# One attention-plus-experts layer on one core: Relu of q and k twice on ScalarE, a router product in packed halves, and the second normalisation moved from ScalarE to VectorE

## The chip, the cores and the metric

The program runs on 1 core of one Trainium2 chip. The metric is the device time in microseconds (us) of one execution; lower is better. The kernel before took 1677.18, 1677.18 and 1680.01 us in three runs, median 1677.18 us.

## What is computed

The input `x` holds G = 32 graphs of N = 512 nodes with D = 256 features, `adj` a 512x512 mask of zeros and ones for each. The layer has two halves, each behind a layer norm without scale and with a residual:

```
xn = layernorm(x)
v, q, k = relu(xn @ W + b) each
att = softmax(q @ k.T * adj - 9e15 * (1 - adj))
x = x + relu(att @ v @ Wo + bo)

t = layernorm(x)
probs = softmax(t @ router_w.T)          # 8 experts
the two largest, scaled to sum 1: combine
x = x + t + sum_e combine[e] * (gelu(t @ w1[e] + b1[e]) @ w2[e] + b2[e])
```

All inputs and the output are float32.

## The kernel before, in words

The program is written engine by engine: TensorE, VectorE (DVE), ScalarE (ACT), GpSimd (POOL) and SyncE (SP) each have a list of instructions in a fixed order, and semaphores tie the lists together. Nothing is scheduled by a tool: an instruction that waits holds up all that stand behind it on its engine.

There are two phases. The first handles the 32 graphs one by one, in `graph(g)` of every engine, from some 30 to some 1015 us; a short tail then finishes the routing of the last two graphs, until the second phase starts at some 1061 us. The second phase runs the eight experts over blocks of 256 routed rows; the change does not touch it.

**Precision.** Most products are made of fp32r operands, each split into a rounded half (`_hi`) and the rest (`_lo`), and take three matmuls (`split3`, lines 880 to 886: hi·hi, hi·lo, lo·hi). The half is made by a copy to fp32r, usually on ScalarE from PSUM, and the rest by a subtraction on VectorE (`lo_of`, lines 570 to 574). Only the router product (line 915) takes plain f32 operands: the profile shows its two matmuls as four records.

**One graph, in TensorE's order** (lines 945 to 1010): scores of graph g into banks 4 to 7 (with the small rank product of graph g-2 in between), v into banks 0 and 1, the transposes of the softmax (L978), the transposes of the next normalised input (L892), attention times v, then q and k of graph g+1 in four units `qk(g+1, 0..3)` into banks 4 to 7. After the third unit stand the transposes of the second normalisation of graph g-1 (`route_in`, L908), after the fourth the router product (`route_logitsT`, L915), then the two halves of the output projection with four small transposes of the logits between them (`route_logits`, L921).

**q and k** (lines 460 to 465 and 602 to 606): ScalarE applies Relu and bias from PSUM into `qk_f`, which shares the memory of `prob`; VectorE copies that to `qk_hi` (L604) and subtracts to make `qk_lo` (L574, `w_hi<-prob,w_hi` in the profile, as `qk_hi` and `qk_lo` lie in the room of the expert weights `w12_hi`, which the trace calls `w_hi`).

**The second normalisation** (of `x1`, the first half's result): VectorE makes the statistics (`stats2`, L578 to L588), GpSimd the root (`root("2")`, L357, and L359), ScalarE applies it (`apply2`, L440 `rows<-x`) into `rows`, from which TensorE transposes it for the router and GpSimd scatters it to DRAM for the experts.

**GpSimd's order in one graph** (lines 390 to 406): six of the eight scatters of graph g-2 (L380), the root of the second normalisation of g-1, the other two scatters, the row numbers (L364, L366), the residual sum `base` (L372), the root of the first normalisation of g+2 (L357), the mask of graph g+1 (`neg_of_mask`, L350).

**VectorE's order in one graph** (lines 716 to 784): products with the mask and row maxima (L724, L729) with steps of the routing of g-2 between them, residuals (L806), rests of v, `slots_out` (L683, which lets the scatters go), rests of the softmax and of the next input, `stats2(g-1)`, `stats1(g+2)`, rests of the attention output (`oT_lo`), the four units of q and k, then `projected(g, 0)` (L797), `route_choose(g-1)` (L622 to L636) and `projected(g, 1)`.

## Time and profile of the kernel before

| what | value |
|---|---|
| median of three runs | 1677.18 us |
| the profiled execution's own time | 1676.97 us |
| its span, first to last instruction | 1675.1 us |
| TensorE (PE) busy | 1445.9 us, 86% |
| VectorE (DVE) busy | 1306.4 us, 78% |
| GpSimd (POOL) busy | 1009.5 us, 60% |
| ScalarE (ACT) busy | 899.3 us, 54% |
| mean granted TensorE clock | 0.973 of full speed |

The busy shares are means over two phases with different limits. The page's slices show TensorE busy 90% or more through the first phase and 80% or more through the second, with a dip of about 60 us between them. One graph repeats with hardly a difference, so that the timeline of a single graph in the middle, read engine by engine, stands for some thirty of them. A busy time of TensorE is not a rate: its matmuls overlap, and the distance between starts tells what one costs.

### The profile page before, as it was taken

What the parts mean: (1) busy time and instruction counts of PE and PEld (TensorE: products, weight loads), DVE (VectorE), ACT (ScalarE), POOL (GpSimd) and SP (SyncE); (2) the same over time, 40 slices, a digit from 0 to 9 for tenths busy, and PEclk for the clock granted to TensorE, in tenths of its full rate; (3) what the DMA queues carried; (4) which work ended last, traced back from release to release, by engine and by line L of the source; (5) the groups of instructions that cost most, each with busy time, mean ns of one, the idle gap of its engine ahead of it and who ended that gap; (6) DMA issues with size and microseconds to landing.
All of it is one profiled execution on the core that took longest, in us unless ns stands there. A gap on an engine that the chain in (4) does not pass through costs nothing. (4 is left out here: it accounts for less than half of the span.)

```text
span 1675.1 us, 38161 instructions
## 1 busy us (share of the span) xinstructions
PE 1445.9 (86%) x9486; PEld 1226.1 (73%) x9487; DVE 1306.4 (78%) x3778; ACT 899.3 (54%) x1922; POOL 1009.5 (60%) x815
## 2 busy tenths in 40 slices
PE   6999999999999999999999993488888888888880
PEld 5877777787787777777876771488777778777770
DVE  6888898898898888888887886377777777777770
ACT  4555555555455455455555544266666666666660
POOL 3245645545546546456455446277877878787785
PEclk9999999999999999999999996699999999999995
DMA  9233343333333333333332222387777777777764
GB/s 307 90 124 120 110 136 114 118 130 113 114 133 109 114 137 106 114 140 107 111 142 99 103 100 78 98 136 129 129 127 127 123 124 130 124 129 127 123 91 47
DMA packets 144924, 202.47 MB, mean 121 GB/s; under 512 B 13220, under 2 KB 102200, under 8 KB 144760
## 3 DMA queue, kind: packets, MB, share of 16 engines
q1 hardware_dynamic: 92608, 127.80, 24.0%
q0 software_dynamic: 52096, 74.11, 23.7%
q10 hardware_dynamic: 184, 0.15, 0.1%
q8 instruction: 14, 0.23, 0.1%
q14 instruction: 22, 0.18, 0.0%
HBM read 111.15 MB, written 90.85 MB: 121 GB/s over the span
## 5 line engine op out<-in xcount | busy, mean ns | idle before, releaser
L1145 POOL DMA_INDIRECT out_rows<-y,token x270 | 465.6, 1724 | 140.7 <-issue 71.6
L380 POOL DMA_INDIRECT rows_dram<-rows,slot x256 | 256.7, 1003 | 434.9 <-DVE slot L683 351.6
L1297 PE MATMUL bank<-xT_hi,now 128*128 128x256 f32 x540 | 163.7, 303 | 94.5 <-DVE xT_lo L1251 93.7
L1183 ACT ACTIVATE h_sb<-bank,b_all 128x256 f32<-128x256 f32 x270 | 113.5, 472 | 211.8 <-PE bank L1299 211.8
L1297 PEld LDWEIGHTS bank<-xT_hi,now 128*128 128x128 f32 x540 | 102.0, 189 | 118.4 <-issue 115.3
L494 ACT ACTIVATE prob<-prob,neg_max 128x512 f32<-128x512 f32 x128 | 92.2, 721 | 153.7 <-DVE neg_max L729 153.7
L1297 PE MATMUL bank<-w_hi,h_hi 128*128 x540 | 162.2, 300 | 1.3 <-DVE h_hi L1258 1.3
L574 DVE TENSOR_TENSOR w_hi<-prob,w_hi 128x512 fp32r<-128x512 f32 x128 | 149.3, 1166 | 4.4
L1299 PE MATMUL bank<-xT_hi,now 128*128 128x256 f32 x540 | 152.6, 283 | 0.0
L1298 PE MATMUL bank<-xT_lo,now 128*128 128x256 f32 x540 | 152.3, 282 | 0.0
L1298 PE MATMUL bank<-w_lo,h_hi 128*128 x540 | 150.8, 279 | 0.0
L1299 PE MATMUL bank<-w_hi,h_lo 128*128 x540 | 150.6, 279 | 0.0
L1238 DVE TENSOR_TENSOR y<-bank,b_all 128x512 f32<-128x512 f32 x135 | 93.4, 692 | 71.0 <-issue 55.1
L604 DVE CAST w_hi<-prob 128x512 fp32r<-128x512 f32 x128 | 59.4, 464 | 102.7 <-ACT prob L464 102.7
L1191 ACT ACTIVATE y<-y,gate 128x256 f32<-128x256 f32 x270 | 124.6, 520 | 2.7 <-DVE y L1238 2.6
L1258 DVE CAST h_hi<-h_sb 128x512 fp32r<-128x512 f32 x135 | 77.3, 572 | 56.4 <-ACT h_sb L1183 55.0
L357 POOL TENSOR_TENSOR rstd<-var_eps,minus_half 128x4 f32<-128x4 f32 x64 | 79.6, 1244 | 54.4 <-DVE var_eps L588 53.7
L440 ACT ACTIVATE rows<-x,norm_bias,rstd 128x256 f32<-128x256 f32 x128 | 66.4, 590 | 82.6 <-POOL norm_bias L359 82.6
L884 PE MATMUL bank<-w_hi 128*128 128x512 f32 x256 | 103.2, 403 | 3.1 <-DVE w_hi L574 3.1
L884 PE MATMUL bank<-w_hi,v_hi 128*128 128x512 f32 x256 | 103.6, 405 | 0.9 <-DVE w_hi L574 0.9
L1297 PEld LDWEIGHTS bank<-w_hi,h_hi 128*128 128x128 f32 x540 | 102.0, 189 | 1.5 <-issue 1.5
L1299 PEld LDWEIGHTS bank<-xT_hi,now 128*128 128x128 f32 x540 | 102.6, 190 | 0.0
(188 smaller groups left out, 4673.0 us busy)
## 6 DMA issues: line engine op xcount, KB each, us to landing
xrow<-rows_dram SPq DMA_DIRECT2D x135, 272.0 KB, 2.8
adj_t<-in_adj SPq DMA_DIRECT2D x32, 1024.0 KB, 5.3
x_norm<-in_x SPq DMA_DIRECT2D x32, 512.0 KB, 3.5
x_res<-in_x SPq DMA_DIRECT2D x32, 512.0 KB, 3.9
out_rows<-x SPq DMA_DIRECT2D x32, 512.0 KB, 2.9
out_rows<-y,token POOLq DMA_INDIRECT x270
w_lo<-in_L_ffn_w SPq DMA_DIRECT2D x16, 256.0 KB, 6.0
rows_dram<-rows,slot POOLq DMA_INDIRECT x256, 2.5
```

The costliest lines, as they stand in the source:

```text
L357: pool.tensor_tensor(rstd[n][:], var_eps[n][:], minus_half[:], ALU.pow).then_inc(root_step[n], 1)
L380: pool.indirect_dma_start(rows_dram, bass.IndirectOffsetOnAxis(ap=slot[:, q, k, t:t + 1], axis=0), rows[:, q, t, :], None).then_inc(scatte ...
L494: act.activation(prob[:, t, :], prob[:, t, :], ACT.Exp, bias=neg_max[:, t:t + 1], scale=-1.0, accum_out=row_sum[:, t:t + 1]).then_inc(prob ...
L574: return dve.tensor_tensor(dst, src, hi.bitcast(F32), ALU.subtract)
L884: pe.matmul(dst, a_hi, b_hi, start=start, stop=False)
L1145: pool.indirect_dma_start(out, bass.IndirectOffsetOnAxis(ap=token[:, s, t:t + 1], axis=0), y[:, s, t, :], None, compute_op=ALU.add).then_i ...
L1183: i = act.activation(h_sb[:, s % HSLOTS, c, :], bank[2 + s % 2][:, c * BLOCK:(c + 1) * BLOCK], ACT.Gelu, bias=b1_all[:, bass.ds(e, 1), c:c ...
L1191: i = act.activation(y[:, s, t, :], y[:, s, t, :], ACT.Copy, scale=gate[:, s, t:t + 1])
L1238: dve.tensor_tensor(y[:, s], bank[4 + s % YBANKS][:].rearrange("p (t d) -> p t d", t=TB), b2_all[:, bass.ds(e, 1), :].to_broadcast([P, TB, ...
L1297: pe.matmul(dst, a_hi, b_hi, start=start, stop=False)
L1298: pe.matmul(dst, a_hi, b_lo, start=False, stop=False)
L1299: return pe.matmul(dst, a_lo, b_hi, start=False, stop=stop)
```

## The change

Three edits, and what they need:

1. **q and k.** ScalarE now applies Relu and bias twice from PSUM: once rounded, straight into `qk_hi`, and once in full, back into the PSUM bank that it came from. VectorE's copy is dropped; it makes `qk_lo` from the bank and `qk_hi`. `qk_f` is gone, and with it ScalarE's wait for the softmax transposes.
2. **The router.** `router_t` holds, for each half of the features, 16 columns: eight of the rounded half and eight of its rest. The transposed normalised input is split too (`xn2T_hi` by ScalarE, `xn2T_lo` by VectorE, from PSUM), so that four fp32r matmuls give 16 rows of `logitsT`, and a product with `fold` (two 8x8 identities on top of one another) adds the two sets while it turns them; it takes the place of the transposes.
3. **The second normalisation** is applied by VectorE (four `tensor_scalar`), after `stats1(g+2)` and before `oT_lo`. GpSimd makes its root after four of the eight scatters instead of six.

```diff
-            router_t = sb(ph, "router_t", [P, C, E], F32)
+            router_t = sb(ph, "router_t", [P, C, 2 * E], F32R)
+            fold = sb(ph, "fold", [2 * E, E], F32)
...
-            qk_f = prob
...
+                    EARLY_TILES = T // 2
...
-                            scatter(g - 2, 1 - q, range(T - 1))
+                            scatter(g - 2, 1 - q, range(EARLY_TILES))
                         if not first:
                             root("2", g - 1, xn2_ready)
                         if not early(g):
-                            scatter(g - 2, 1 - q, range(T - 1, T))
+                            scatter(g - 2, 1 - q, range(EARLY_TILES, T))
...
                     def qk(g, u):
                         act.wait_ge(qk_psum, 4 * g + u + 1)
-                        if not early(g, 1):
-                            act.wait_ge(probT_psum, 4 * g)
-                        act.activation(qk_f[:, u, :], bank[4 + u][:], ACT.Relu,
-                                       bias=bias_qk[:, u // C, u % C:u % C + 1]).then_inc(qk_ready, 1)
+                        bias = bias_qk[:, u // C, u % C:u % C + 1]
+                        act.activation(qk_hi[:, u, :], bank[4 + u][:], ACT.Relu, bias=bias).then_inc(qk_hi_ready, 1)
+                        act.activation(bank[4 + u][:], bank[4 + u][:], ACT.Relu, bias=bias).then_inc(qk_relu, 1)
...
-                        if not first:
-                            apply2(g - 1, q, pair)
                         if not last:
                             qk(g + 1, 0)
...
+                    def apply2(g, q, pair):
+                        dve.wait_ge(rstd_ready["2"], g + 1)
+                        if not early(g, 1):
+                            wait_apart(dve, scattered[q], rows_of(q, pair))
+                        for t in range(T):
+                            i = dve.tensor_scalar(rows[:, q, t, 0:D], x1[:, t, :], rstd["2"][:, t:t + 1],
+                                                  norm_bias["2"][:, t:t + 1], ALU.mult, ALU.add)
+                        i.then_inc(xn2_ready, 1)
...
                     def qk(g, u):
-                        dve.wait_ge(qk_ready, 4 * g + u + 1)
-                        dve.tensor_copy(qk_hi[:, u, :], qk_f[:, u, :]).then_inc(qk_hi_ready, 1)
-                        dve.wait_ge(qk_hi_ready, 4 * g + u + 1)
-                        lo_of(qk_lo[:, u, :], qk_f[:, u, :], qk_hi[:, u, :], False).then_inc(qk_lo_ready, 1)
+                        dve.wait_ge(qk_relu, 4 * g + u + 1)
+                        lo_of(qk_lo[:, u, :], bank[4 + u][:], qk_hi[:, u, :], False).then_inc(qk_lo_ready, 1)
+
+                    def route_in(g, c):
+                        dve.wait_ge(xn2T_hi_ready, 2 * g + c + 1)
+                        lo_of(xn2T_lo[:, c, :], bank[2 + c][:], xn2T_hi[:, c, :], False).then_inc(xn2T_lo_ready, 1)
...
                         if load_after:
                             stats1(g + 2)
+                        if not first:
+                            apply2(g - 1, q, pair)
                         for c in range(C):
                             dve.wait_ge(o_hi_ready, 2 * g + c + 1)
                             lo_of(oT_lo[:, c, :], bank[c][:], oT_hi[:, c, :], False).then_inc(o_lo_ready, 1)
                         if not last:
                             for u in range(2 * C):
+                                if u == C and not first:
+                                    for c in range(C):
+                                        route_in(g - 1, c)
                                 qk(g + 1, u)
...
                     for i in range(2):
                         residual(G - 1, i)
                     stats2(G - 1)
+                    apply2(G - 1, 1, G // 2 - 1)
                     route_choose(G - 2)
...
-                    experts(range(0, 9))
+                    experts(range(0, 6))
+                    for c in range(C):
+                        route_in(G - 1, c)
+                    experts(range(6, 9))
...
-                        pe.wait_ge(xn2T_ready, 2 * g + 2)
+                        pe.wait_ge(xn2T_hi_ready, 2 * g + 2)
+                        pe.wait_ge(xn2T_lo_ready, 2 * g + 1)
                         for c in range(C):
-                            i = pe.matmul(bank[2][0:E, :], router_t[:, c, :], xn2T[:, c, :], start=(c == 0), stop=(c == C - 1))
+                            pe.matmul(bank[2][0:2 * E, :], router_t[:, c, :], xn2T_hi[:, c, :], start=(c == 0), stop=False)
+                        for c in range(C):
+                            pe.wait_ge(xn2T_lo_ready, 2 * g + c + 1)
+                            i = pe.matmul(bank[2][0:2 * E, :], router_t[:, c, :], xn2T_lo[:, c, :], start=False, stop=(c == C - 1))
...
-                            i = pe.transpose(bank[3][:, t * E:(t + 1) * E], logitsT[:, t * P:(t + 1) * P], ident[0:E, 0:E])
+                            i = pe.matmul(bank[3][:, t * E:(t + 1) * E], logitsT[:, t * P:(t + 1) * P], fold[:], start=True, stop=True)
```

How the lists of instructions change is shown at three places of one graph in the middle of the loop (line numbers of the changed kernel lie a few lines off those of before).

ScalarE between the attention output (`oT_hi`) and the copy of the logits, before:

```order
L505 CAST oT_hi<-bank0 128x512 [waits o_psum]
L505 CAST oT_hi<-bank1 128x512 [waits o_psum]
...
L440 ACTIVATE rows<-x1,norm_bias2,rstd2 128x256 [waits scattered1]
L440 ACTIVATE rows<-x1,norm_bias2,rstd2 128x256 x3
...
L464 ACTIVATE prob<-bank4,bias_qk 128x512 [waits probT_psum,qk_psum]
...
L464 ACTIVATE prob<-bank5,bias_qk 128x512 [waits probT_psum,qk_psum]
...
L523 COPY xn2T<-bank2 128x512 [waits xn2T_psum]
...
L523 COPY xn2T<-bank3 128x512 [waits xn2T_psum]
...
L464 ACTIVATE prob<-bank6,bias_qk 128x512 [waits probT_psum,qk_psum]
```

and in the change:

```order
L503 CAST oT_hi<-bank0 128x512 [waits o_psum]
L503 CAST oT_hi<-bank1 128x512 [waits o_psum]
...
L462 ACTIVATE w12_hi<-bank4,bias_qk 128x512 [waits qk_psum]
L463 ACTIVATE bank4<-bank4,bias_qk 128x512
...
L462 ACTIVATE w12_hi<-bank5,bias_qk 128x512 [waits qk_psum]
L463 ACTIVATE bank5<-bank5,bias_qk 128x512
...
L519 CAST xn2T_hi<-bank2 128x512 [waits xn2T_psum]
...
L519 CAST xn2T_hi<-bank3 128x512 [waits xn2T_psum]
...
L462 ACTIVATE w12_hi<-bank6,bias_qk 128x512 [waits qk_psum]
L463 ACTIVATE bank6<-bank6,bias_qk 128x512
```

The four applications of the second normalisation are gone from ScalarE, and each unit of q and k has two Relus instead of one (`w12_hi` is where `qk_hi` lies).

VectorE between the statistics of the two normalisations and the second unit of q and k, in the change:

```order
L583 TENSOR_SCALAR var_eps1<-mv1 128x4
...
L598 TENSOR_SCALAR rows<-x1,rstd2,norm_bias2 128x256 [waits scattered1]
L598 TENSOR_SCALAR rows<-x1,rstd2,norm_bias2 128x256 x3
L569 TENSOR_TENSOR oT_lo<-bank0,oT_hi 128x512 [waits o_hi_ready]
L569 TENSOR_TENSOR oT_lo<-bank1,oT_hi 128x512 [waits o_hi_ready]
...
L569 TENSOR_TENSOR w12_hi<-bank4,w12_hi 128x512 [waits qk_relu]
...
L569 TENSOR_TENSOR w12_hi<-bank5,w12_hi 128x512 [waits qk_relu]
L569 TENSOR_TENSOR xn2T_lo<-bank2,xn2T_hi 128x512 [waits xn2T_hi_ready]
L569 TENSOR_TENSOR xn2T_lo<-bank3,xn2T_hi 128x512 [waits xn2T_hi_ready]
```

Before, `oT_lo` stood right behind the statistics, and each unit was a CAST from `prob` and a subtraction from `prob`; now four TENSOR_SCALAR stand ahead of `oT_lo`, the CASTs are gone, and the subtractions read the bank.

GpSimd at the start of a graph, in the change:

```order
L383 DMA rows_dram<-rows,slot 133376x272 [waits id_ready,gates_ready,slots_ready]
L383 DMA rows_dram<-rows,slot 133376x272 x3
L360 TENSOR_TENSOR rstd2<-var_eps2,minus_half 128x4 [waits var2_ready,xn2_ready]
L362 TENSOR_TENSOR norm_bias2<-neg_mean2,rstd2 128x4 [waits root2_step]
L383 DMA rows_dram<-rows,slot 133376x272 [waits id_ready,gates_ready,slots_ready]
L383 DMA rows_dram<-rows,slot 133376x272 x3
```

Before, six scatters stood ahead of the two steps of the root and two behind them; now it is four and four.

## Rows read from the trace of the kernel before

**Rows 1.** The page's first part: busy us (share of the span) xinstructions of each engine.

```profile
PE 1445.9 (86%) x9486; PEld 1226.1 (73%) x9487; DVE 1306.4 (78%) x3778; ACT 899.3 (54%) x1922; POOL 1009.5 (60%) x815
```

**Rows 2.** Timeline of TensorE, one graph: start us, us, engine, line, op, xcount [idle before].

```profile
508.27 0.39 PE L885 MATMUL bank<-xnT_lo,wk_hi 128*128 128x512 f32 x1
508.51 0.40 PE L886 MATMUL bank<-xnT_hi,wk_lo 128*128 128x512 f32 x1
509.94 1.09 PE L908 MATMUL bank<-ident,rows 128*128 128x128 f32 x8 [1.04 <-ACT rows L440]
...
512.36 1.88 PE L915 MATMUL bank<-xn2T,router_t 128*8 128x512 f32 x4
514.17 0.39 PE L884 MATMUL bank<-wo_hi,oT_hi 128*128 128x256 f32 x1
...
515.80 0.41 PE L921 MATMUL bank<-ident,logitsT 8*128 8x8 f32 x4
...
527.12 1.97 PE L978 MATMUL bank<-ident,prob 128*128 128x128 f32 x16
...
541.05 1.09 PE L908 MATMUL bank<-ident,rows 128*128 128x128 f32 x8 [1.07 <-ACT rows L440]
```

**Rows 3.** Timeline of ScalarE in the same graph.

```profile
507.81 2.08 ACT L440 ACTIVATE rows<-x,norm_bias,rstd 128x256 f32<-128x256 f32 x4 [2.49 <-POOL norm_bias L359]
509.80 1.24 ACT L464 ACTIVATE prob<-bank,bias_qk 128x512 f32<-128x512 f32 x2
...
514.28 0.58 ACT L527 COPY logitsT<-bank 8x512 f32<-8x512 f32 x1 [1.12 <-PE bank L915]
...
526.26 0.71 ACT L494 ACTIVATE prob<-prob,neg_max 128x512 f32<-128x512 f32 x1
```

**Rows 4.** Timeline of VectorE in the same graph.

```profile
506.01 1.28 DVE L574 TENSOR_TENSOR oT_lo<-bank,oT_hi 128x512 fp32r<-128x512 f32 x2
...
511.62 0.42 DVE L604 CAST w_hi<-prob 128x512 fp32r<-128x512 f32 x1
512.07 2.73 DVE L574 TENSOR_TENSOR w_hi<-prob,w_hi 128x512 fp32r<-128x512 f32 x1
...
516.85 0.87 DVE L797 SCALAR_TENSOR_TENSOR y_sb<-bank,row_inv,bo_rows 128x256 f32<-128x256 f32 x2
...
518.38 0.38 DVE L627 TENSOR_TENSOR shifted<-logits,top 128x32 f32<-128x32 f32 x1
...
519.55 0.29 DVE L633 TENSOR_TENSOR is_top<-expert_no,top_at 128x32 f32<-128x32 f32 x2
...
529.04 0.16 DVE L683 CAST slot<-slot_f 128x8 uint32<-128x8 f32 x1
```

**Rows 5.** Timeline of GpSimd in the same graph.

```profile
502.87 0.96 POOL L380 DMA_INDIRECT rows_dram<-rows,slot  x1 [0.30 <-issue]
...
506.38 1.04 POOL L357 TENSOR_TENSOR rstd<-var_eps,minus_half 128x4 f32<-128x4 f32 x1
...
508.45 1.04 POOL L380 DMA_INDIRECT rows_dram<-rows,slot  x1 [0.75 <-issue]
...
514.22 1.49 POOL L357 TENSOR_TENSOR rstd<-var_eps,minus_half 128x4 f32<-128x4 f32 x1
...
516.34 2.37 POOL L350 TENSOR_SCALAR neg_mask<-adj_t 128x2048 f32<-128x2048 f32 x1
```

**Rows 6.** One line's instructions: GpSimd's mask line, its durations (min/median/max).

```profile
L350 POOL TENSOR_SCALAR neg_mask<-adj_t x32: 1897/2368/2384, 13.7 to 982.3; 128x2048 f32<-128x2048 f32 x32
```

**Rows 7.** Timeline of VectorE after the last graph.

```profile
1020.83 0.18 DVE L622 COPY logits<-bank 128x32 f32<-128x32 f32 x1
...
1024.68 0.19 DVE L644 TENSOR_REDUCE gate_sum<-expo 128x4 f32<-128x32 f32 x1 [1.55 <-ACT expo L531]
```

**Rows 8.** Timeline of ScalarE after the last graph.

```profile
1022.45 2.07 ACT L440 ACTIVATE rows<-x,norm_bias,rstd 128x256 f32<-128x256 f32 x4 [5.59 <-POOL norm_bias L359]
```

**Rows 9.** Timeline of GpSimd after the last graph.

```profile
1045.10 4.54 POOL L380 DMA_INDIRECT rows_dram<-rows,slot  x1 [0.30 <-issue]
```

More of the change, by code:

```diff
@@ L136, in build_program @@
             rows = sb(ph, "rows", [P, 2, T, ROW], F32)
-            xn2T = sb(ph, "xn2T", [P, C, N], F32)
+            xn2T_hi = sb(ph, "xn2T_hi", [P, C, N], F32R)
+            xn2T_lo = sb(ph, "xn2T_lo", [P, C, N], F32R)
             neg_max = sb(ph, "neg_max", [P, T], F32)
@@ L147, in build_program @@
             norm_bias = {n: sb(ph, f"norm_bias{n}", [P, T], F32) for n in "12"}
-            logitsT = sb(ph, "logitsT", [E, N], F32)
+            logitsT = sb(ph, "logitsT", [2 * E, N], F32)
             logits = sb(ph, "logits", [P, T, E], F32)
@@ L219, in build_program @@
             xn2T_psum = sem("xn2T_psum")
-            xn2T_ready = sem("xn2T_ready")
+            xn2T_hi_ready = sem("xn2T_hi_ready")
+            xn2T_lo_ready = sem("xn2T_lo_ready")
             logitsT_psum = sem("logitsT_psum")
@@ L448, in apply1 @@
                         norm("1", xn, x_norm).then_inc(xn_ready, 1)
-                    def apply2(g, q, pair):
-                        act.wait_ge(rstd_ready["2"], g + 1)
-                        if not early(g, 1):
-                            act.wait_ge(scattered[q], rows_of(q, pair))
-                        norm("2", rows[:, q], x1).then_inc(xn2_ready, 1)
                     def xnT(g, c):
@@ L522, in route_in @@
                             act.wait_ge(xn2T_psum, 2 * g + c + 1)
-                            act.copy(xn2T[:, c, :], bank[2 + c][:]).then_inc(xn2T_ready, 1)
+                            act.copy(xn2T_hi[:, c, :], bank[2 + c][:]).then_inc(xn2T_hi_ready, 1)
                     def route_logits(g):
                         act.wait_ge(logitsT_psum, g + 1)
-                        act.copy(logitsT[:], bank[2][0:E, :]).then_inc(logitsT_ready, 1)
+                        act.copy(logitsT[:], bank[2][0:2 * E, :]).then_inc(logitsT_ready, 1)
                     def route_exp(g):
@@ L548, in _ @@
                     experts(range(0, 4))
-                    apply2(G - 1, 1, G // 2 - 1)
                     route_exp(G - 2)
@@ L714, in _, with graph @@
                                       expert_no[:].unsqueeze(1).to_broadcast([P, E, E]), ALU.is_ge)
-                    def graph(g, q, first=False, last=False, load_after=True):
+                    def graph(g, q, pair, first=False, last=False, load_after=True):
                         if not first:
@@ L784, in graph @@
                         projected(g, 1)
+                        if last:
+                            for c in range(C):
+                                route_in(g - 1, c)
                     def rest_of_v(g, i):
@@ L807, in residual @@
                                                  x_res[:, 2 * i:2 * i + 2, :], ALU.max, ALU.add).then_inc(x1_ready, 1)
-                    graph(0, 1, first=True)
-                    graph(1, 0)
+                    graph(0, 1, 0, first=True)
+                    graph(1, 0, 0)
                     with dve.Fori(1, G // 2 - 1) as i:
-                        graph(2 * i, 1)
-                        graph(2 * i + 1, 0)
-                    graph(G - 2, 1, load_after=False)
-                    graph(G - 1, 0, last=True, load_after=False)
+                        graph(2 * i, 1, i - 1)
+                        graph(2 * i + 1, 0, i)
+                    graph(G - 2, 1, G // 2 - 2, load_after=False)
+                    graph(G - 1, 0, G // 2 - 1, last=True, load_after=False)
                     for i in range(2):
@@ L911, in route_logitsT @@
                     def route_logitsT(g):
-                        pe.wait_ge(xn2T_ready, 2 * g + 2)
+                        pe.wait_ge(xn2T_hi_ready, 2 * g + 2)
+                        pe.wait_ge(xn2T_lo_ready, 2 * g + 1)
                         for c in range(C):
-                            i = pe.matmul(bank[2][0:E, :], router_t[:, c, :], xn2T[:, c, :], start=(c == 0), stop=(c == C - 1))
+                            pe.matmul(bank[2][0:2 * E, :], router_t[:, c, :], xn2T_hi[:, c, :], start=(c == 0), stop=False)
+                        for c in range(C):
+                            pe.wait_ge(xn2T_lo_ready, 2 * g + c + 1)
+                            i = pe.matmul(bank[2][0:2 * E, :], router_t[:, c, :], xn2T_lo[:, c, :], start=False, stop=(c == C - 1))
                         i.then_inc(logitsT_psum, 1)
```

10 lines of the change are left out of this document (7 added, 3 removed).

## The prediction

> **What bounds the kernel now.** I read the page's first part, then one graph in the middle of the first phase engine by engine, then the tail behind the last graph. The second phase is not touched; what the change can move lies in the graphs.
>
> The first part says that TensorE is busy 86% of the span and VectorE 78% [rows 1]. The timeline shows that within a graph TensorE is hardly ever idle. A graph takes 541.05 - 509.94 = 31.11 us [rows 2]. The one wait that counts is ahead of the eight transposes L908: the matmul before them starts at 508.51, a full matmul of this size holds the engine 508.51 - 508.27 = 0.24 us, so they could start at 508.75, and start at 509.94. They wait for ScalarE's four applications of the second normalisation, which run from 507.81 to 509.89 and which themselves wait for GpSimd's root [rows 2, 3]. So each graph loses 1.19 us there.
>
> Two other engines are close behind. TensorE starts the softmax transposes at 527.12; ScalarE's last exponential ended at 526.97 [rows 2, 3]. The exponentials follow VectorE, whose row of work up to `slots_out` at 529.04 starts at 512 [rows 4]. And VectorE has a link with GpSimd: at 512.07 a subtraction of two operands in SBUF took 2.73 us instead of the 0.64 us that one from PSUM takes (two in 1.28 us), and at 518.38 a tiny one took 0.38 us and ended at 518.76, when the mask line L350 ended (516.34 + 2.37 = 518.71) [rows 4, 5]. VectorE's two-operand SBUF instructions wait out what GpSimd is running. The learner should see two loops: TensorE's own work, and VectorE's `slots_out` to GpSimd's list to VectorE's `is_top` and back to `slots_out`.
>
> **The change part by part**, in one graph.
>
> *The second normalisation.* GpSimd's root starts after the fourth scatter instead of the sixth: the fourth ends at 502.87 + 0.96 = 503.83, and from the root's start to the moment that its user starts took 507.81 - 506.38 = 1.43 us, so the values are there at about 505.3 [rows 3, 5]. VectorE reaches `apply2` where `oT_lo` stood, 506.01 [rows 4]; it does not wait. Four `tensor_scalar` of 256 columns have no row. The nearest is the cast of 512 columns, SBUF to SBUF, 0.42 us: half of it is 0.21, four are 0.85; the other end is half the subtraction's time, 0.32 to 0.35, four are 1.4. I take 0.25 each, 1.0 together, as the form (one tensor input) is the cast's. They end at 507.1, or 507.5 at the worst, well ahead of 508.75. The whole 1.19 us goes: **-1.19**.
>
> *The router.* Two f32 products cost TensorE 514.17 - 512.36 = 1.81 us, 0.45 for each of four records [rows 2]. Four fp32r products of 512 columns cost 0.24 each, 0.96 together: **-0.85** (nothing at the other end, if narrow weights made them as dear as the records now). VectorE's first rest `xn2T_lo` must be there. The transposes, 1.09 us long, end at 509.8, ScalarE's two copies at half a microsecond each at 510.6, the rests at 510.6 and 511.3; TensorE gets to the router at 512.36 - 1.19 = 511.2 and needs the second rest 0.5 later. No wait. The four small transposes (0.41 us [rows 2]) become four f32 products, which by the router's row take two records each: eight at 0.1, so **+0.3** (0 to 0.45).
>
> Sum on TensorE: 31.11 - 1.19 - 0.85 + 0.3 = **29.4 us**.
>
> *q and k on ScalarE.* `apply2` frees 2.08 us, four more Relus cost 4 x 0.62 = 2.5 [rows 3]. A Relu into PSUM has no row; I take the 0.62 of the same one into SBUF (bounds 0.5 to 1.2, twice it). Units 3 and 4 run from 510.6 to 513.1 and their last rest ends at 513.8, just as TensorE ends the first half of the projection (515.80 less 1.19 and 0.85: 513.8 [rows 2]). The logits' copy, 0.58 us [rows 3], ends there too, when TensorE wants it. So ScalarE is level with TensorE, not ahead of it; up to half a microsecond of it is hidden, since the scores start only after the second half of the projection, two microseconds later.
>
> *q and k on VectorE.* Four casts (0.45 with their gap) and the 2.1 us that the subtraction at 512.07 lost behind GpSimd's `base` go; a subtraction that reads PSUM beside one SBUF operand is not held. In come 1.0 us of `apply2` and two rests at 0.6. VectorE reaches `projected` at 513.8 instead of 516.85, and `is_top` 519.55 - 516.85 = 2.7 later, at 516.5 instead of 519.55 [rows 4].
>
> *What is late next.* There GpSimd's mask is running. `is_top` has two SBUF operands, so it waits for the mask's end, and the second loop decides: from `slots_out` (529.04 + 0.16 = 529.20, a period earlier 498.09) to the mask's end 518.71 is 20.62 us, and from `is_top` (519.55) to the next `slots_out` (529.20) 9.65 [rows 4, 5]. Together 30.27 us. But part of GpSimd's list was itself held by the casts: its second root took 1.49 where the first took 1.04 [rows 5], and the mask 2.37 where its shortest was 1.90 [rows 6]. Without the casts: 30.27 - 0.45 - 0.47 = **29.35 us**. On the other side stands `apply2`: it falls on the fifth scatter (the old seventh, which started 508.45 - 506.38 = 2.07 after the root, now at 505.9). At the tail a scatter took 4.54 us instead of 0.96 under a run of VectorE subtractions [rows 9]. So `apply2` can add from 0 to its own length, 1.0 us. I take 0.2: the two hinder each other only where the scatter's own access to SBUF falls into that microsecond, and I don't see it for most of its 0.96 us.
>
> The two loops are thus 29.4 and 29.55; I take 29.5, a gain of **1.6 us** in each of the 30 graphs (1 to 30) that have a router between q, k and the projection: 48 us.
>
> *The ends.* Behind the last graph `apply2` waits on VectorE for the root (1022.45 [rows 8]), and `route_choose` behind it: it took 1020.83 to 1023.13 (1024.68 less its idle 1.55 [rows 7]), 2.3 us. The next step now starts at 1022.45 + 1.0 + 2.3 = 1025.75 instead of 1024.68: +1.1, and the last 16 scatters and the phase's end go with it. In the prologue a few small instructions and one Relu more are worth some +0.5.
>
> Sum against the profiled execution: 1676.97 - 48 + 1.6 = **1630.6 us**, say 1631. The median of the runs, 1677.18, is 0.2 us from that execution, so the sum needs no correction.
>
> **A rule to weigh.** The mean says that a scatter takes 0.96 us whatever VectorE does; one row says 4.54 [rows 9]. The Trainium skill, "SBUF — State Buffer", section "SBUF: two separate sides", says that VectorE's two-port or two-input SBUF instructions and GpSimd share one port pair as an exclusive lock held for a whole instruction, and that GpSimd cannot write a scatter's descriptors meanwhile. The 2.73 us row agrees. By it all of `apply2` would be lost to GpSimd in each graph, and the time would be rival A's.
>
> **The rivals.**
>
> *A. `apply2` holds up the scatters in full.* The second loop is 29.35 + 1.0 = 30.35 us, the gain 0.76 x 30 = 23, the time 1656; with half of it 1641. For it: the 4.54 us row, and four instructions back to back. Against it: a scatter need not be at SBUF for the whole of its 0.96 us, and of each graph's eight only one meets `apply2`. Chance 0.2 for a time from 1640 to 1658.
>
> *B. TensorE alone decides.* If the logits' products cost nothing more than the transposes and `is_top` gets in ahead of the mask, the period is 31.11 - 1.19 - 0.85 = 29.07, the gain 2.04 x 30 = 61, the time 1617. For it: the mask starts within a microsecond of `is_top`. Chance 0.13.
>
> *C. Slower: starvation of a scatter.* If the whole of 4.54 - 0.96 = 3.58 us came once a graph, the second loop would be 29.35 + 3.58 = 32.9 us, 1.8 over the present period, and the time 1677 + 54 + 2 = 1733. It decides from 1.8 us on (31.11 - 29.35), and that needs VectorE to run locking instructions for so long on end; behind `apply2` stand subtractions from PSUM, which don't hold. Chance 0.03.
>
> *D. The wait only moves.* If Relu into PSUM took twice as long, ScalarE would end the last unit 2.5 us later, VectorE would reach `is_top` at 519.0, and the period would come out near 30.6: 1664. Within 0.2% of no change it ends only if the other gains fail too: 0.02.
>
> **How the numbers follow.** The forecast, 1621 to 1640, has 0.62, A 0.2, B 0.13, D and what lies near it 0.02, C 0.03. The range takes the forecast's case, most of B and half of A: 1615 to 1648. Faster by over 0.2% (about 3.4 us, what a measurement of this kernel can tell from no change) are the forecast, A, B and most of D: 0.94. Within it 0.02, slower 0.04.
>
> **What would show it.** In the changed profile: no idle time ahead of the transposes of `rows`; router products 0.24 us apart; a graph in 29.5 us; `is_top` directly behind the end of GpSimd's mask; the fifth scatter at most 0.2 to 0.4 us longer than the others. Wrong would be: a scatter of 2 us beside `apply2` (A or C), VectorE idle ahead of `apply2`, Relus into PSUM of over 0.8 us (D), or TensorE waiting for `logitsT` by more than 0.3 us.

## The result and the profile after

The changed kernel took 1710.89 us (median of four runs, 1704.75 to 1714.29) against 1677.18 before (1677.09 to 1680.01): a ratio of 1.0193, 95% interval [1.0162, 1.0224]. It is slower by 34 us where 46 us less had been forecast. The profiled execution took 1704.75 us, its span is 1703.0 us, the mean granted clock 0.952 instead of 0.973.

The place is found with the view of who waited for whom. VectorE, in the whole span; the columns are total us, times, and the longest:

```profile
DVE prob L734 <- issue: 72.3, 13, 5.8
```

The kernel before has no such row for this line (L724 there). Thirteen times VectorE stood for 5.6 us ahead of the first product with the mask, and no semaphore that the profile shows ended it ("issue"). VectorE's list runs the graphs 2 to 29 in a hardware loop, two graphs to a pass (`dve.Fori(1, G // 2 - 1)`): 14 passes, thus 13 jumps back to the loop's head, and L734 is the first arithmetic instruction at that head. Its timeline at one of the jumps:

```profile
529.53 1.43 DVE L637 CAST top_at<-top_at 128x8 f32<-128x8 uint32 x1
...
531.44 0.87 DVE L815 SCALAR_TENSOR_TENSOR y_sb<-bank,row_inv,bo_rows 128x256 f32<-128x256 f32 x2
537.93 0.69 DVE L734 SCALAR_TENSOR_TENSOR prob<-bank,adj_t 128x512 f32<-128x512 f32 x1 [5.62 <-issue]
```

From 532.31 to 537.93 it does nothing. ScalarE's exponentials come after it, TensorE's softmax transposes after these (last column: idle time, and who ended it):

```profile
540.15 0.72 ACT L492 ACTIVATE prob<-prob,neg_max 128x512 f32<-128x512 f32 x1 [9.00 <-DVE neg_max L739]
```

```profile
544.28 3.67 PE L1004 MATMUL bank<-ident,prob 128*128 128x128 f32 x16 [5.43 <-ACT prob L492]
```

The sixteen transposes wait 5.43 us and then take 3.67 instead of 1.97 [rows 2]. Why, the stretches show. Columns: stretch, its length, then busy us of TensorE, its weight loads, VectorE, ScalarE and GpSimd, the granted clock, the DMA share and GB/s:

```profile
526.00:532.00 6.00, 6.00 (x41) 5.34 (x39) 5.28 (x23) 2.85 (x7) 4.69 (x4) 1.00 0.25 89
532.00:538.00 6.00, 6.00 (x51) 5.36 (x50) 0.38 (x2) 0.00 (x0) 0.00 (x0) 1.00 0.27 90
538.00:541.00 3.00, 0.84 (x8) 0.63 (x6) 3.00 (x11) 0.81 (x2) 0.00 (x0) 1.00 0.01 3
541.00:545.00 4.00, 0.72 (x4) 0.73 (x5) 4.00 (x15) 3.11 (x8) 0.00 (x0) 0.82 0.29 79
545.00:550.00 5.00, 5.00 (x24) 4.90 (x23) 3.13 (x7) 2.52 (x6) 2.20 (x3) 0.50 0.75 279
550.00:556.00 6.00, 6.00 (x27) 4.81 (x26) 5.58 (x23) 1.81 (x4) 3.02 (x4) 0.97 0.19 70
```

TensorE has work until some 538.8 and almost none from there to 544; its granted clock goes from 1.00 to 0.50 (the lower of its two levels, 1.2 GHz) and is back at 0.97 in the stretch from 550. So a jump costs twice. GpSimd's mask line shows graphs with and without a jump in turn:

```profile
501.63 1.91 POOL L353 TENSOR_SCALAR neg_mask<-adj_t 128x2048 f32<-128x2048 f32 x1 [0.19 <-issue]
...
529.01 1.93 POOL L353 TENSOR_SCALAR neg_mask<-adj_t 128x2048 f32<-128x2048 f32 x1 [0.18 <-issue]
...
565.77 1.92 POOL L353 TENSOR_SCALAR neg_mask<-adj_t 128x2048 f32<-128x2048 f32 x1 [0.19 <-issue]
...
595.54 1.91 POOL L353 TENSOR_SCALAR neg_mask<-adj_t 128x2048 f32<-128x2048 f32 x1 [0.18 <-issue]
```

27.4 and 29.8 us from one start to the next without, 36.8 with. The 27.4 is a stray: in the other graphs from 300 to 660 us it is 29.0 to 29.8 without a jump and 35.8 to 37.7 with one. Before, every graph took 31.1 us [rows 2]. One more row points to the cause, the queue that loads instructions (page, part 3), here below the page's row of TensorE's busy time; before, that queue carried 22 packets:

```profile
PE 1438.7 (84%) x9614; PEld 1276.4 (75%) x9615; DVE 1310.6 (77%) x3844; ACT 910.7 (53%) x1922; POOL 955.7 (56%) x815
...
q14 instruction: 88, 0.71, 0.1%
```

Sixty-six packets more are some five for each of 13 jumps, (0.71 - 0.18) MB / 66 = 8 KB each. So the theory is that VectorE waits for its own code at each jump, because the change moved the loop in VectorE's list; the first rival is that something else in the changed loop holds it.

### The profile page after: what moved, and what is told of

It reads as the page before. It is cut to its first block and busy times, and to the rows that moved or that the text cites. A ratio compares the mean times of both kernels' runs of the same rounds, so it can differ in the third digit from the quotient of the medians.

```text
span 1703.0 us, 38419 instructions
## 1 busy us (share of the span) xinstructions
PE 1438.7 (84%) x9614; PEld 1276.4 (75%) x9615; DVE 1310.6 (77%) x3844; ACT 910.7 (53%) x1922; POOL 955.7 (56%) x815
## 5 line engine op out<-in xcount | busy, mean ns | idle before, releaser
L1171 POOL DMA_INDIRECT out_rows<-y,token x270 | 460.3, 1705 | 141.2 <-issue 64.6
L569 DVE TENSOR_TENSOR w_hi<-bank,w_hi 128x512 fp32r<-128x512 f32 x256 | 169.9, 682 | 32.6 <-ACT bank L463 32.6
L1323 PEld LDWEIGHTS bank<-xT_hi,now 128*128 128x128 f32 x540 | 102.3, 189 | 113.8 <-issue 109.0
L1264 DVE TENSOR_TENSOR y<-bank,b_all 128x512 f32<-128x512 f32 x135 | 93.4, 691 | 69.3 <-issue 53.3
L734 DVE SCALAR_TENSOR_TENSOR prob<-bank,adj_t 128x512 f32<-128x512 f32 x128 | 87.6, 684 | 75.0 <-issue 72.3
L1004 PE MATMUL bank<-ident,prob 128*128 128x128 f32 x512 | 82.9, 331 | 70.0 <-ACT prob L492 70.0
L1004 PEld LDWEIGHTS bank<-ident,prob 128*128 128x128 f32 x512 | 75.0, 174 | 73.8 <-ACT prob L492 73.1
L1284 DVE CAST h_hi<-h_sb 128x512 fp32r<-128x512 f32 x135 | 69.4, 514 | 55.9 <-ACT h_sb L1209 55.0
L360 POOL TENSOR_TENSOR rstd<-var_eps,minus_half 128x4 f32<-128x4 f32 x64 | 66.5, 1040 | 78.8 <-DVE var_eps L583 78.7
L462 ACT ACTIVATE w_hi<-bank,bias_qk 128x512 fp32r<-128x512 f32 x128 | 89.5, 699 | 35.7 <-PE bank L908 31.5
L445 ACT ACTIVATE xn<-x_norm,norm_bias,rstd 128x256 f32<-128x256 f32 x128 | 66.5, 591 | 74.5 <-POOL norm_bias L362 74.5
```

The costliest lines, as they stand in the source:

```text
L569: return dve.tensor_tensor(dst, src, hi.bitcast(F32), ALU.subtract)
L1004: i = pe.transpose(bank[4 + m][:, t * P:(t + 1) * P], prob[:, t, m * P:(m + 1) * P], ident[:])
L1171: pool.indirect_dma_start(out, bass.IndirectOffsetOnAxis(ap=token[:, s, t:t + 1], axis=0), y[:, s, t, :], None, compute_op=ALU.add).then_i ...
L1264: dve.tensor_tensor(y[:, s], bank[4 + s % YBANKS][:].rearrange("p (t d) -> p t d", t=TB), b2_all[:, bass.ds(e, 1), :].to_broadcast([P, TB, ...
L1323: pe.matmul(dst, a_hi, b_hi, start=start, stop=False)
```

## The experiments

The edits are given against the changed kernel, if nothing else is said. "Place" is a count in VectorE's list of instructions. The list leaves out some small ones, so places are good for comparing versions, not for the distance from the program's start or for a loop's exact length. The loop stands at 160 to 385 in the kernel before, and at 156 to 387 in the changed one.

### Moving VectorE's loop

Four or 32 small fills ahead of the loop; three instructions fewer ahead of it (`ones` and `fold` made on GpSimd, `not_after` compared behind the loop); four fills in the kernel before:

```diff
+            spare = sb(ph, "spare", [P, 4], F32)
...
+                    for n in range(4):
+                        dve.memset(spare[:, n:n + 1], 0.0)
                     with dve.Fori(1, G // 2 - 1) as i:
```

```diff
-                    dve.memset(ones[:].bitcast(F32), 1.0)
+                    pool.memset(ones[:].bitcast(F32), 1.0)
...
-                    dve.tensor_tensor(fold[:], ident[0:2 * E, 0:E], ident[0:2 * E, E:2 * E], ALU.add)
+                        pool.tensor_tensor(fold[:], ident[0:2 * E, 0:E], ident[0:2 * E, E:2 * E], ALU.add)
```

> The changed kernel with four tiny memsets (128x1, on a tile that nothing reads) ahead of VectorE's loop over the graphs, so that the loop's first instruction stands at place 160 of VectorE's list as in the kernel before, and its branch at 391 instead of 385. Theory 'code at the loop's head': the 5.6 us that VectorE stands idle at each of the 13 jumps back come because the change moved the loop's start from place 160 to 156; then the idle times are gone here and the time is about 1705 - 72 = 1633 us. Theory 'code at the loop's end': they come because the change moved the branch from 385 to 387; then all 13 stay (391 is farther still), and the time stays at 1705 to 1711. Theory 'length': a loop of 231 instead of 225 instructions is too long wherever it stands; they stay. Theory 'a semaphore, not code': they stay, and the instruction queue's packets are no part of it.

> The changed kernel with three small VectorE instructions taken from ahead of the loop: the memset of ones and the sum for fold go to GpSimd's prologue, the comparison not_after goes behind the loop. The loop stands at 153 to 384 of VectorE's list (156 to 387 in the changed kernel, 160 to 385 in the kernel before). Theory 'code at the loop's end': the branch is back ahead of 385, so the 13 idle times of 5.6 us are gone and the time is 1630 to 1640 us. Theory 'code at the loop's head': the start is farther ahead, all 13 stay, 1705 to 1711. Theories 'length' and 'a semaphore': all 13 stay. Where they are gone, the packets of the instruction queue q14 fall from 88 to about the 22 of the kernel before.

> The kernel before with the same four tiny memsets ahead of VectorE's loop: 164 to 389 instead of 160 to 385, and nothing else. Theory 'code at the loop's end': the branch now stands behind 387, so the kernel before gets 13 idle times of some 5.6 us and takes some 30 to 70 us longer than 1677, without any of the change's parts. Theories 'code at the loop's head', 'length' and 'a semaphore': no difference, 1677.

> The changed kernel with 32 tiny memsets ahead of VectorE's loop: 188 to 419. Theory 'code at the loop's end': still across the same boundary, 13 idle times stay, about 1707 (32 memsets cost 2 us). Theory 'code at the loop's head': gone if the boundary lies ahead of 160, about 1635. Theory 'length': stay.

The changed kernel's row is that of the section above.

| version | loop at | us (median, runs) | ratio to before | jumps that wait | packets |
|---|---|---|---|---|---|
| before | 160 to 385 | 1678.84 (7) | | none | 22 |
| changed | 156 to 387 | 1710.89 (4) | 1.0193 [1.0162, 1.0224] | 13 | 88 |
| changed, 4 fills | 160 to 391 | 1619.60 (4) | 0.9648 [0.9632, 0.9664] | none | 22 |
| changed, 3 fewer | 153 to 384 | 1724.44 (4) | 1.0278 [1.0255, 1.03] | 13 | 87 |
| before, 4 fills | 164 to 389 | 1680.77 (1) | | none | 22 |
| changed, 32 fills | 188 to 419 | 1619.33 (1) | | none | 22 |

Four instructions that compute nothing take 91 us away. VectorE's waits are 72 of them, and 1633 us was expected; what went with them is read off TensorE further below. That it is the head of the loop that counts, not where its end lies, the rows say: with three instructions fewer the same loop ends earlier than in the changed kernel (384 against 387) and waits all the same; with four more it ends at 391, with 32 more at 419, and it doesn't wait. So it isn't the loop's length of 231 either, and no semaphore, as the fills signal none. The version with three fewer took 1724 us where 1705 to 1711 were expected; each of its jumps has a second wait.

The version with three fewer shows where the border lies. Its VectorE waits twice at a jump, ahead of the instruction at place 157 (L731) and ahead of the one at place 160 (L651). Three of the 13 waits at L731 are put down to TensorE in the trace; at L651 all 13 are "issue":

```profile
543.64 0.69 DVE L731 SCALAR_TENSOR_TENSOR prob<-bank,adj_t 128x512 f32<-128x512 f32 x1 [4.51 <-issue]
545.89 0.19 DVE L651 TENSOR_REDUCE gate_sum<-expo 128x4 f32<-128x32 f32 x1 [1.56 <-issue]
```

In the changed kernel the first arithmetic instruction stands at 160 itself, and there is one wait. In the version with four fills the first instruction behind the jump stands at 161, and there is none. By the theory, the code up to a border at 158 to 160 is no longer there when VectorE jumps back, and is loaded anew, and then the block that follows.

### The kernel before, with its loop moved

The change may have had a part in the wait besides moving the loop. So in the kernel before four instructions went from ahead of the loop: the fills of `bv_stage`, `ones` and `rows` to GpSimd, `not_after` behind the loop. And the changed kernel got 256 fills.

```diff
-                    dve.memset(bv_stage, 0.0).then_inc(bias_zeroed, 1)
-                    dve.memset(ones[:].bitcast(F32), 1.0)
-                    dve.memset(rows[:], 0.0).then_inc(rows_zeroed, 1)
...
-                    dve.tensor_tensor(not_after[:], expert_no[:].unsqueeze(2).to_broadcast([P, E, E]),
```

> The kernel before with four VectorE instructions fewer ahead of the loop (three fills moved to GpSimd, the comparison not_after moved behind the loop), so that the loop starts at place 156 of VectorE's list, where the changed kernel's does; nothing inside the loop differs from the kernel before. Theory 'place of the loop': VectorE stands still at its 13 jumps back for 4.8 to 5.8 us each, the instruction queue carries some 88 packets instead of 22, and the time is 1740 to 1770 us (1677 + 13 x 5 to 7). Rival 'the change's own instructions do it': no stall, 22 packets, 1672 to 1682 us.

> The changed kernel with 256 small fills ahead of VectorE's loop. Theory 'blocks of 256 instructions' (the skill's figure): the loop lies as before the fills against the blocks, the 13 stalls of some 5.5 us and some 66 extra packets of the instruction queue stay, 1700 to 1735 us. Rival 'any place behind 160 will do': no stall, 22 or a few packets more, 1619 to 1635 us.

The kernel before, its loop at 156 to 381 and nothing in it changed, took 1765.5 us (1764.91 to 1767.24), 1.0524 [1.0505, 1.0544] of its former time. Its waits of VectorE and its instruction queue:

```profile
DVE prob L720 <- issue: 85.0, 13, 6.8
```

```profile
q14 instruction: 87, 0.71, 0.1%
```

6.5 us for each jump, more than the 4.8 to 5.8 expected, with nothing of the change in the loop. With 256 fills the changed kernel took 1717.11 us (one run), with 89 packets and the waits back (13 of 5.5 us or more, and one of 0.7 at the first entry):

```profile
DVE prob L735 <- issue: 75.1, 14, 5.9
```

So 32 places cure it and 256 places bring it back; the time that the fills themselves take can't be the cure. The Trainium skill, "Runtime: NRT & Kernel Launch", section "Instruction fetch mechanics", says that most engines hold 512 instructions, refilled in blocks of 256, and that a taken branch to a block which isn't held stops the engine until that block is fetched. The runs agree with blocks of 256, though blocks of 128 or 64 would bring the waits back after 256 places too, and with a fetch at the jump (66 packets more for 13 jumps). Which blocks an engine still holds at a jump back, they do not settle: with blocks of 256 a loop at 188 to 419 crosses a border too, and doesn't wait.

### The parts of the change, each undone, with the loop out of the way

These four have 32 fills, so that no jump waits (22 or 23 packets in each); 1619.33 us without a further edit, and 1618.32 (four runs) when it was run again beside the last version below.

> The changed kernel with 32 fills ahead of VectorE's loop (1619.3 us without this edit) and the router back in f32: two f32 products, four small transposes, no rests of xn2T on VectorE. By the prediction's terms (-0.85 and +0.3 on TensorE per graph) 30 x 0.55 = 16 us come back: 1636. By the rows of the version with four fills (fold products 0.98 instead of 0.34, router products 0.92 instead of 1.81) 30 x 0.25 = 8 us: 1627. Rival 'VectorE with GpSimd decides': the two rests of 0.6 that go make it 1600 to 1619.

> The changed kernel with 32 fills ahead of VectorE's loop, and GpSimd's second root behind six scatters of a pair again instead of four. If the early root is what removes the stall ahead of the transposes, VectorE waits some 1.9 us ahead of the second normalisation and the transposes 0.8 us or more: 1640 to 1680. Rival 'the move to VectorE alone does it': 1617 to 1623.

> The changed kernel with 32 fills ahead of VectorE's loop, and the second normalisation applied on ScalarE again, ahead of the Relus. If ScalarE is level with TensorE, as predicted, its 2.1 us make units 3 and 4 of q and k and the logits late by 1.5 to 2.1 us per graph: 1660 to 1685. Rival 'the early root suffices, ScalarE has room': 1610 to 1625.

> The changed kernel with 32 fills ahead of VectorE's loop, and q and k by one Relu into SBUF on ScalarE, with cast and rest on VectorE, as before. If VectorE's casts and their wait behind GpSimd were a bound of their own, as predicted, 1645 to 1680 (VectorE 1.8 to 3.9 us later at is_top per graph, less what was slack). Rival 'TensorE decides anyway': 1615 to 1625.

The lines of the four edits, in this order (the router's and the last two restore what stood there before):

```diff
-                            pe.matmul(bank[2][0:2 * E, :], router_t[:, c, :], xn2T_hi[:, c, :], start=(c == 0), stop=False)
...
+                            i = pe.matmul(bank[2][0:E, :], router_t[:, c, :], xn2T[:, c, :], start=(c == 0), stop=(c == C - 1))
```

```diff
-                    EARLY_TILES = T // 2
+                    EARLY_TILES = T - 1
```

```diff
                             act.copy(oT_hi[:, c, :], bank[c][:]).then_inc(o_hi_ready, 1)
+                        if not first:
+                            apply2(g - 1, q, pair)
```

```diff
-                        lo_of(qk_lo[:, u, :], bank[4 + u][:], qk_hi[:, u, :], False).then_inc(qk_lo_ready, 1)
+                        dve.tensor_copy(qk_hi[:, u, :], qk_f[:, u, :]).then_inc(qk_hi_ready, 1)
+                        dve.wait_ge(qk_hi_ready, 4 * g + u + 1)
+                        lo_of(qk_lo[:, u, :], qk_f[:, u, :], qk_hi[:, u, :], False).then_inc(qk_lo_ready, 1)
```

| version | us (4 runs) | ratio to before | one graph, us |
|---|---|---|---|
| router in f32 | 1637.44 | 0.9752 [0.9736, 0.9769] | 29.75 |
| root after six scatters | 1661.10 | 0.9897 [0.9881, 0.9914] | 30.40 |
| second normalisation on ScalarE | 1639.71 | 0.9764 [0.9748, 0.978] | 29.76 |
| q and k by cast and rest | 1672.36 | 0.9956 [0.994, 0.9973] | 30.76 |

A graph with all parts takes 29.0 us. The losses, 0.75, 1.4, 0.75 and 1.75, add up to more than the 2.1 gained over 31.11, as each part undone alone brings a bound back that the others had helped to move.

*Router:* 18 us, near the 16 of the prediction's terms, though not by them alone. TensorE's rows give 0.45: the f32 products with the gaps ahead and behind cost 2.02 from start to start and the packed ones 0.93, the products with `fold` 0.98 and the transposes 0.34. Some 0.28 more lie around the softmax transposes: from the last product with the bias of v to the first of attention 3.78 us (537.56 to 541.34) instead of 3.50 (524.13 to 527.63).

*Root after six:* as expected, with the wait on VectorE, and TensorE behind it twice:

```profile
558.46 1.38 DVE L599 TENSOR_SCALAR rows<-x,rstd,norm_bias 128x256 f32<-128x256 f32 x4 [1.61 <-POOL norm_bias L363]
```

```profile
559.90 1.09 PE L933 MATMUL bank<-ident,rows 128*128 128x128 f32 x8 [0.60 <-DVE rows L599]
...
562.89 0.40 PE L941 MATMUL bank<-xn2T_hi,router_t 128*16 128x512 f32 x1 [0.50 <-DVE xn2T_lo L570]
```

Moving the second normalisation to VectorE without the earlier root would have moved the wait with it.

*On ScalarE:* neither theory. The earlier root lets the transposes start without a wait there too, but ScalarE's 2.08 us delay the Relus, VectorE waits for the first of them, and TensorE then for VectorE's first rest `xn2T_lo`:

```profile
550.48 0.69 DVE L579 TENSOR_TENSOR w_hi<-bank,w_hi 128x512 fp32r<-128x512 f32 x1 [1.51 <-ACT bank L470]
```

```profile
552.98 0.64 PE L938 MATMUL bank<-xn2T_hi,router_t 128*16 128x512 f32 x2 [0.23 <-DVE xn2T_lo L579]
```

Of 2.08 us 0.75 show in the graph, and TensorE's rows hold them: the router products start 0.63 behind the matmul before them (552.35) instead of 0.23, and the stretch around the softmax transposes is 3.86 (536.67 to 540.53) instead of 3.50. The expectation took ScalarE to be level with TensorE throughout. In the version with four fills it is so at the logits' copy, which ends at 541.99 where TensorE wants it from 542.15 on; but ahead of the casts of the transposes ScalarE stood idle for 0.81, 0.16 and 0.60 us, 1.57 together, and that took up most of the 2.08. How much VectorE gives back, which has 1.5 us less to do, isn't told apart.

*q and k:* as expected, and the dearest part to undo. VectorE is busy for 29.77 of the 30.76 us (the third of the busy times, after the two of TensorE), and one of its casts takes 2.36 us instead of 0.42 [rows 4] while GpSimd runs its residual sum (L377, 570.03 to 572.42):

```profile
543.87:574.63 30.76, 29.66 (x185) 24.79 (x184) 29.77 (x94) 14.82 (x30) 16.12 (x16) 1.00 0.36 121
```

```profile
570.35 2.36 DVE L611 CAST w_hi<-prob 128x512 fp32r<-128x512 f32 x1
```

### A shorter product with `fold`

```diff
-                            i = pe.matmul(bank[3][:, t * E:(t + 1) * E], logitsT[:, t * P:(t + 1) * P], fold[:], start=True, stop=True)
+                            i = pe.transpose(bank[3][:, t * 2 * E:(t + 1) * 2 * E], logitsT[:, t * P:(t + 1) * P], ident[0:2 * E, 0:2 * E])
...
-                        dve.tensor_copy(logits[:].rearrange("p t e -> p (t e)"), bank[3][:, 0:T * E]).then_inc(route_step, 1)
+                        halves = bank[3][:, 0:T * 2 * E].rearrange("p (t h e) -> p t e h", t=T, h=2)
+                        dve.tensor_reduce(logits[:], halves, AX.X, ALU.add).then_inc(route_step, 1)
```

> The changed kernel with 32 fills ahead of VectorE's loop, and the logits turned by four transposes of 16 rows instead of the f32 products with fold; VectorE's copy of the logits becomes a sum over the two halves. TensorE then has 0.65 us less per graph (0.99 for the fold products, 0.34 for transposes). If TensorE alone decides, 30 x 0.65 = 19 us go: 1600. Rival 'the loop of VectorE and GpSimd lies right behind' (VectorE has 27.25 us of work and 1.4 us of a held cast in the 29.0): 1612 to 1620, and idle time appears on TensorE.

> The changed kernel with 32 fills ahead of VectorE's loop once more, beside the version with the halves added: 1617 to 1623 by the first look (1619.3).

1616.03 us, 0.9623 [0.9606, 0.964], and 1618.32 for the version beside it, 0.964 [0.9623, 0.9657]: no difference that the intervals tell. The transposes cost 0.35 as meant, but a graph still takes 28.99 us, and TensorE now waits:

```profile
525.58 0.28 PE L910 MATMUL bank<-wv_hi,xnT_lo 128*128 128x256 f32 x1
526.19 1.97 PE L1006 MATMUL bank<-ident,prob 128*128 128x128 f32 x16 [0.33 <-ACT prob L492]
```

The second loop lies right behind TensorE, as the rival had it. Both kernels beat the one before by 3.6 to 3.8%.

## Why the prediction was wrong

**The step that failed** is the sum over the graphs: "The two loops are thus 29.4 and 29.55; I take 29.5, a gain of 1.6 us in each of the 30 graphs". It was taken as given that a graph costs what its instructions and waits cost, wherever the loop stands in the list. The change takes a net four instructions out of VectorE's list ahead of its loop (casts of the first graphs above all), and moved the loop's head from 160 to 156; the 13 jumps back then cost 7.2 us each, and the same move alone costs the kernel before 7.1 us each. That a border of a block of code lies between is the theory that fits all runs. Nothing in the rows of before shows that border, since by it the loop stood just behind; but the place of the loop in VectorE's list was no term of the sum, and no rival had it. The rival for a slower kernel (C, a starved scatter) named a wait that doesn't exist: the scatters beside `apply2` take what they took.

**What it cost.** The mask line, first and last start of its 32, in the version with four fills and in the changed kernel, the page's row of TensorE of the former, and its instruction queue:

```profile
L354 POOL TENSOR_SCALAR neg_mask<-adj_t x32: 1901/1919/1942, 13.4 to 921.0; 128x2048 f32<-128x2048 f32 x32
```

```profile
L353 POOL TENSOR_SCALAR neg_mask<-adj_t x32: 1900/1917/1943, 12.8 to 1014.0; 128x2048 f32<-128x2048 f32 x32
```

```profile
PE 1417.6 (88%) x9614; PEld 1255.1 (78%) x9615; DVE 1312.8 (81%) x3848; ACT 909.7 (56%) x1922; POOL 961.6 (60%) x815
...
q14 instruction: 22, 0.18, 0.0%
```

With the loop in its place the masks take 907.6 us instead of 968.6 [rows 6]; in the changed kernel 1001.2. The difference of 93.6 us is 13 times 7.2. VectorE's waits are 72.3 us, and TensorE is busy 1438.7 - 1417.6 = 21.1 us longer with the same work, at its lower clock. That the two add up to 93.4 isn't a rule: in the kernel before with its loop moved the masks take 92.6 us more (12.6 to 1073.8), with waits of 85.0 us and TensorE busy 20.6 us longer (1466.5).

**The other steps** can be read in the version with four fills, which does all that the change does. Its time, 1619.6 us, is within the range, just below the forecast's own 1621 to 1640: a gain of 59 us rather than 46. TensorE in one graph:

```profile
537.30 0.39 PE L911 MATMUL bank<-xnT_hi,wk_lo 128*128 128x512 f32 x1
537.53 1.03 PE L933 MATMUL bank<-ident,rows 128*128 128x128 f32 x8
...
539.80 0.63 PE L941 MATMUL bank<-xn2T_hi,router_t 128*16 128x512 f32 x2
540.27 0.63 PE L944 MATMUL bank<-xn2T_lo,router_t 128*16 128x512 f32 x2
540.73 0.28 PE L909 MATMUL bank<-wo_hi,oT_hi 128*128 128x256 f32 x1
...
542.24 1.05 PE L950 MATMUL bank<-fold,logitsT 16*128 16x8 f32 x8
543.23 0.39 PE L909 MATMUL bank<-wo_hi,oT_hi 128*128 128x256 f32 x1
```

- *The stall of 1.19 us* ahead of the transposes is gone: 537.53 is 0.23 behind the matmul before it.
- *Router:* four products in 540.73 - 539.80 = 0.93 (0.96 forecast); with the gaps ahead and behind, which the f32 products had, 1.09 less than before.
- *The products with `fold`* were mis-sized: 0.99 from start to start against 0.34, +0.65 where +0.3 was taken, above the upper bound of 0.45. Eight records, as taken, but 0.12 each instead of 0.1, and the transposes that they replace cost 0.34 instead of the 0.41 of their row.
- *Relu into PSUM* takes 0.65 us by itself, and 0.57 to the next start where another follows at once (540.85 to 541.42); 0.62, half of two, was assumed. Rival D falls:

```profile
535.52 0.65 ACT L464 ACTIVATE bank<-bank,bias_qk 128x512 f32<-128x512 f32 x1
```

- *`apply2`* takes 534.87 to 536.35, 1.48 us instead of 1.0, above the other end of 1.4. It was taken for the form of the cast, but four of 256 columns at 0.37 each are nearer to the other end. VectorE does not wait ahead of it. The first row below is the end of the second loop: the cast of the two largest, held until the mask ends at 515.25 + 1.93 = 517.18, with `is_top` right behind it, as forecast:

```profile
515.81 1.39 DVE L638 CAST top_at<-top_at 128x8 f32<-128x8 uint32 x1
517.24 0.29 DVE L640 TENSOR_TENSOR is_top<-expert_no,top_at 128x32 f32<-128x32 f32 x2
...
526.74 0.15 DVE L690 CAST slot<-slot_f 128x8 uint32<-128x8 f32 x1
...
534.87 1.57 DVE L599 TENSOR_SCALAR rows<-x,rstd,norm_bias 128x256 f32<-128x256 f32 x4
536.35 1.28 DVE L570 TENSOR_TENSOR oT_lo<-bank,oT_hi 128x512 fp32r<-128x512 f32 x2
```

GpSimd in the same graph:

```profile
515.25 1.93 POOL L354 TENSOR_SCALAR neg_mask<-adj_t 128x2048 f32<-128x2048 f32 x1 [0.19 <-issue]
527.72 1.07 POOL L384 DMA_INDIRECT rows_dram<-rows,slot  x1 [10.54 <-DVE slot L690]
...
532.92 1.04 POOL L361 TENSOR_TENSOR rstd<-var_eps,minus_half 128x4 f32<-128x4 f32 x1 [0.32 <-DVE var_eps L584]
...
534.99 1.04 POOL L384 DMA_INDIRECT rows_dram<-rows,slot  x1 [0.75 <-issue]
536.33 0.96 POOL L384 DMA_INDIRECT rows_dram<-rows,slot  x1 [0.30 <-issue]
...
544.24 1.92 POOL L354 TENSOR_SCALAR neg_mask<-adj_t 128x2048 f32<-128x2048 f32 x1 [0.18 <-issue]
```

- *The fifth scatter* (534.99) takes 1.04 us beside `apply2`, as long as the one behind the root took before (508.45 [rows 5]), the next 0.96: no hold, and rival A falls. The rule that was weighed (the Trainium skill, "SBUF — State Buffer", "SBUF: two separate sides") speaks of instructions in a two-port mode or with two SBUF inputs. This `tensor_scalar` has one tensor input and takes as long for 256 columns (0.41 us in the median) as the cast for 512 (0.42 [rows 4]); it keeps no scatter waiting here. The other direction shows: the cast of eight columns is held by the mask for 1.4 us.
- *The second loop* was 29.55 in the forecast: 20.62 less 0.92 and 0.2 more, then 9.65. It measures 526.89 (end of `slots_out`) to 546.16 (end of the mask), 19.27, then a gap of 0.06 and 517.24 to 526.89, 9.65 again: 28.98 us. GpSimd's part is 0.6 shorter than forecast. More of its instructions were longer before than the two counted; that the casts had held these too is argued, not shown. Four others took 0.26, 0.54, 2.52 and 0.47 before (L364, L366, L372, L359) and take 0.20, 0.20, 2.39 and 0.20, 0.80 less. `apply2` adds nothing; the earlier root costs 0.3, as it now waits for the statistics (532.92).
- *TensorE's sum* was 29.4: by the rows 31.11 - 1.20 (the stall: 1.43 from the matmul ahead to the transposes before, 0.23 now) - 1.09 + 0.65 = 29.47. That this comes so near 29.4 is luck: the router's gain was taken 0.24 too small and the cost of `fold` 0.35 too small, and the two nearly cancel. Besides, the stretch around the softmax transposes, where TensorE had waited a little before, is 0.31 shorter (3.50 instead of 3.81), which no term held; 0.17 more stay open. The period is 29.0 us, and TensorE is busy in all of it:

```profile
515.25:544.24 28.99, 28.99 (x184) 24.76 (x183) 27.25 (x89) 16.84 (x35) 15.02 (x16) 1.00 0.38 129
```

- *The ends:* from the last mask's start to the span's end 1675.1 - 982.3 = 692.8 before and 1615.9 - 921.0 = 694.9 with four fills: +2.1 where +1.1 was taken for the tail.

Rival B (TensorE alone, 1617 us) has nearly the time of the version with its loop in place, but not its mechanism: with the shorter turn of the logits TensorE waits, and the graph takes as long.

## What to carry to other kernels

Before a change to a kernel with a hardware loop on an engine is judged, look at the waits of each engine ahead of the first instruction of its loop, and at the packets of the instruction queue: waits that nothing ends, once a pass, with more packets, point to a loop's head in a block of code that is no longer held. A few idle instructions ahead of the loop tell in one run whether that is so, and here they turned 34 us of loss into 59 us of gain. When parts of a change are undone one at a time to see what each is worth, put the loop out of the way first, and don't add the parts up: here they share two loops of 29.0 us.

## What was not expected of the hardware

- A jump back of VectorE's loop cost VectorE 5.6 us of waiting and some five packets of instructions in the changed kernel, and 6.5 us in the kernel before with its loop moved; four places in the list decide, and 256 more bring the wait back.
- Such a wait of one engine costs TensorE's clock as well: it was busy for 1.6 of the 7 us from 538 to 545, and had 0.50 granted over the next 5; in the whole run it is busy 21 us longer.
- ScalarE's Relu from PSUM back into the same bank costs 0.65 us, less than the rounded one into SBUF (0.69).
- A scatter of GpSimd isn't held by VectorE's `tensor_scalar` of 256 columns (1.04 us beside it, and 1.04 behind the same root before), while VectorE's cast of eight columns is held by GpSimd's mask for 1.4 us.
